# Two sequences in one loop: both attentions as one stream of 64 steps, all other work as items between them

## The chip, the cores and the metric

The kernel runs on one core of a Trainium2 chip. The metric is the device time of one launch, in microseconds (us). The core's engines run side by side, each through its own list of instructions in order, and wait for one another through semaphores: TensorE (PE: matrix products and transposes), VectorE (DVE), ScalarE (ACT: functions such as Exp and Gelu), GpSimd (POOL) and SyncE (SP, which issues most DMAs). PEld is the loading of PE's weights. A matrix product is written to PSUM, 8 banks of 128x512 fp32, and DVE or ACT has to read it from there before the bank is used again.

## What is computed

Two pre-norm transformer layers on 32 independent sequences of 512 tokens with 256 channels. Layer 0 has causal attention (16 heads of 16) on queries and keys that pass two low-rank products, rope and Gelu, and then a mixture of four experts with a top-2 router and a short convolution. Layer 1 has plain attention and then a pattern network, whose first product (2048 patterns, Gelu, a sum over the tokens) is needed from every sequence before the rest of that network can run once for all.

```python
x = L0_attn_x                                    # (32, 512, 256)
x = x + _L0_attn_ref(_layernorm(x), ...)         # causal, 16 heads
x = x + _L0_ffn_ref(_layernorm(x), ...)          # router, 4 experts, convolution
x = x + _L1_attn_ref(_layernorm(x), ...)         # not causal
x = x + _L1_ffn_ref(_layernorm(x), ...)          # gelu(x @ patterns.T).mean(tokens), top-k ...
```

## The kernel before

One loop of 32 passes (`Fori(0, B)`), one sequence in each, and behind it the pattern network. Everything that must be exact is a product of three fp32r terms (high x high, high x low, low x high); `product`, L960, emits them. A pass goes through its stages one after the other on every engine: norm 0, the projections c, qc, kc, qr, qs, kr, ks and v, attention 0, output projection, norm 1, the experts (`g`, `u`, `d` for e = 0 to 3), norm 2, qk and v, attention 1, output projection, norm 3.

Attention runs on heads in pairs (the two heads of a pair sit in rows 0 to 63 and 64 to 127 of `q_stack` and `k_stack`). An item `s` is one 128-row block of scores of a pair (L992, mask L996), of which DVE takes the negative row maxima (L741). An item `m` turns a group of maxima into rows (PE L1058, ACT copy L594) and SP writes them by two 8 KB DMAs into two more rows of `q_stack` (L500). An item `t` computes the same scores transposed, with the maxima subtracted by these rows (L1009, mask L1013), and ACT takes Exp of them into `probs` (L603). An item `pv` weighs the values (L1026) into `o_bank`. Four keys blocks kt x two pairs jp make a group; there are eight groups, four in each layer: 64 `t` and 64 `s` in a pass. `n` normalizes (PE L1075, DVE L759, L762), `y` turns back (PE L1084, ACT L588, DVE L770).

`q_stack` and `k_stack` are filled from DRAM: the projections are stored to `qk_dram` and read back in another shape by 12 DMAs for each half of the heads (SP, L484 and L491), since this moves rows between partitions. PE waits for them at the head of each attention.

The order inside attention is a list, `attention_items(layer)`: 8 + LEAD = 16 `s` first, then in turn two `t`, one `pv` and two `s`. The 16 Gelu products `f` of the pattern network (L1037, ACT L568; each 128 patterns x 512 tokens, of the sequence before, whose transposed norm 3 lies in `xt3`) are put at fixed places where PE would wait (`FILL_PLACES`). Seven PSUM banks are one ring, used in order by everything, `s` and `t` taking two banks each; the eighth is `o_bank`. All waits are counts on semaphores.

The router (L862 to L885) is a chain of 21 small DVE instructions, each waiting for the last. The convolution is 18 POOL instructions (L539).

Of the kernel before, what the change touches and what calls it, by code (L numbers as in the profile page):

```python
# [42 lines left out]
def _cols(n):  # L43
# [30 lines left out]
BANKS = 7  # L74

FILL_PLACES = (("start", 1), ("stack0", 2), ("max0", 1), ("end0", 1), ("norm1", 2), ("router", 1), ("norm2", 2), ("stack1", 2),  # L80
               ("max1", 1), ("end1", 1), ("norm3", 2))
FILL = {}
for _place, _n in FILL_PLACES:
    _at = sum(len(r) for r in FILL.values())
    FILL[_place] = range(_at, _at + _n)
assert sum(_n for _, _n in FILL_PLACES) == FT


M0_AT = 1
M_AT = 1  # L90
LEAD = 8
PER_UNIT = 2


def attention_items(layer):

    s = [("s", hf, pr, qt) for hf in range(2) for pr in range(PAIRS) for qt in range(TT)]
    group = 2 * TT
    units = [(hf, g, kt) for hf in range(2) for g in range(2) for kt in range(TT)]
    fills = [("f", n) for n in FILL[f"max{layer}"]]  # L100
    gap = (group + LEAD) // (len(fills) + 1)
    items = []
    for n in range(group + LEAD):
        items.append(s[n])
        if n % gap == gap - 1 and fills:
            items.append(fills.pop(0))
        if n == group + M0_AT:
            items.append(("m", 0, 0))
    done = group + LEAD
    for n, u in enumerate(units):  # L110
        items += [("t", *u, jp) for jp in range(2)]
        if n:
            items.append(("pv", *units[n - 1]))
        items += s[done:done + PER_UNIT]
        done += PER_UNIT
        if n % TT == M_AT and n + TT - M_AT < len(units):
            g = n // TT + 1
            assert done >= (g + 1) * group
            items.append(("m", g // 2, g % 2))
        if n % TT == 1 and n > TT:  # L120
            g = n // TT - 1
            items.append(("n", g // 2, g % 2))
        if n == 2 * TT + 3:
            items.append(("y", 0))
    items.append(("pv", *units[-1]))
    fills = [("f", n) for n in FILL[f"end{layer}"]]
    items += [("n", 1, 1), ("y", 1)] + fills
    return items


ITEMS = [attention_items(layer) for layer in range(2)]


def uses_of(layer, item):

    return [item if item[0] == "f" else (layer, *item)]


def ring_uses():

    def attention(layer):
        return [u for i in ITEMS[layer] if i[0] != "pv" for u in uses_of(layer, i)]

    def norm(n):
        return [("x", n, cc) for cc in range(CC)]

    def fill(place):
        return [("f", n) for n in FILL[place]]

    uses = fill("start") + norm(0) + [(n,) for n in ("c", "qc", "kc", "qr", "qs", "kr", "ks")]  # L150
    uses += [("v", 0, i) for i in range(2)] + fill("stack0")
    uses += attention(0) + [("o", 0, i) for i in range(2)]
    uses += fill("norm1") + norm(1) + [("logits",)]
    for e in range(NEXP):
        uses += [("g", e)] + [("router",)] * (e == 0) + [("u", e)]
        if e == 2:
            uses += fill("router")
        if e:
            uses += [("d", e - 1, i) for i in range(2)]
    uses += [("d", NEXP - 1, i) for i in range(2)] + [("conv", i) for i in range(2)]  # L160
    uses += fill("norm2") + norm(2) + [("qk", hf, n) for hf in range(2) for n in range(2)] + [("v", 1, i) for i in range(2)]
    uses += fill("stack1")
    uses += attention(1) + [("o", 1, i) for i in range(2)]
    uses += fill("norm3") + norm(3)
    return uses
# [4 lines left out]


def width_of(use):
    return 2 if kind_of(use) in ("s", "t") else 1
# [10 lines left out]
RING = ring_uses()  # L184
# [3 lines left out]
_at = 0  # L188
for _u in RING:
    if _at + width_of(_u) > BANKS:  # L190
        _at = 0
    PLACE[_u] = _at
    _at = (_at + width_of(_u)) % BANKS
READ_BY = {who: [u for u in RING if reader_of(u) == who] for who in ("act", "dve")}
# [20 lines left out]
class Signal:  # L215
# [3 lines left out]
    def __init__(self, sem, per_sequence, step=1, ahead=1):  # L219
        self.sem, self.per, self.step, self.ahead = sem, per_sequence, step, ahead  # L220
# [6 lines left out]
def build(nc, x, wpack, wff, cpack, rpack, rope, piw_t, pv, oiw_t, op, out):  # L227
    with ExitStack() as top:
        def sem(name):
            return top.enter_context(nc.semaphore(name))  # L230

        def keep(name, shape, dt=F32):
            return top.enter_context(nc.sbuf_tensor(name, shape, dt))


        acts_sum = keep("acts_sum", [P, FT, B + 1])
        ident = keep("ident", [P, P])
        build_layers(nc, top, sem, acts_sum, ident, x, wpack, wff, cpack, rpack, rope, out)
# [1245 lines left out]
```

## Time and profile before

| | |
|---|---|
| three timed runs | 9321.11 us median (9282.85 to 9336.9) |
| the profiled execution, its own time | 9302.3 us |
| its span, first to last instruction | 9300.1 us |
| mean granted TensorE clock | 0.786 of full speed |
| PE, PEld, DVE, ACT, POOL busy | 7019.5, 3608.9, 4810.1, 3243.1, 1055.8 us |
| bytes moved by DMA | 435.23 MB |

The profile is read in this order: the busy time of each engine over the loop, which says how much work there is; the same by stage, which says whether the engines work at the same time; the waits of PE, by what ended them; and then single instructions in the timeline, from whose start times the cost of one is taken. The granted clock is 1.00 (2.4 GHz) or 0.50 (1.2 GHz) at any moment, and a mean over a stretch says how much of it was at each.

### The profile page before, as it was taken

To read this page: it belongs to the slowest core of one execution; us is meant where nothing else is said; L and a number is where in the kernel's file an instruction comes from. 1 tells how busy PE (TensorE), PEld (TensorE's weight loads), DVE (VectorE), ACT (ScalarE), POOL (GpSimd) and SP (SyncE) were. 2 spreads that over 40 slices of the span, in tenths; PEclk is the share of its full clock that TensorE was granted. 3 is DMA by queue.
4 is the path that set the end of the run, shared out by engine and by line. 5 is a ranking of instruction groups with operands and counts; after the bars stand their busy time and mean duration, and the time that the engine had idled before them with its cause. 6 is when DMAs were issued, how large, how long until landed. Compare 5 with 4: busy or idle time off the path is not lost. (4 is left out here: it accounts for less than half of the span.)

```text
span 9300.1 us, 108864 instructions
## 1 busy us (share of the span) xinstructions
PE 7019.5 (75%) x34801; PEld 3608.9 (39%) x34801; DVE 4810.1 (52%) x8206; ACT 3243.1 (35%) x5029; POOL 1055.8 (11%) x820
## 2 busy tenths in 40 slices
PE   6887787787777878877777887787887778788612
PEld 3433444443443444344444344444434444443300
DVE  4445555454554545455554445455445555454577
ACT  2433332434334334333333333332333343343300
POOL 1101111110111111011111101111101111110100
PEclk8777877888788778778878778787778887887855
DMA  3122212212221221221222122122122212212203
GB/s 80 30 49 51 44 33 51 42 37 51 49 51 29 49 47 32 49 51 37 42 49 47 33 49 51 30 48 51 29 49 51 51 29 49 49 31 49 71 27 126
DMA packets 270818, 435.23 MB, mean 47 GB/s; under 512 B 32288, under 2 KB 101408, under 8 KB 269600
## 3 DMA queue, kind: packets, MB, share of 16 engines
q1 hardware_dynamic: 253216, 409.78, 22.2%
q10 hardware_dynamic: 16896, 16.78, 0.5%
q8 instruction: 353, 5.78, 0.3%
q14 instruction: 353, 2.89, 0.1%
HBM read 254.46 MB, written 167.77 MB: 45 GB/s over the span
## 5 line engine op out<-in xcount | busy, mean ns | idle before, releaser
L741 DVE TENSOR_REDUCE neg_max<-ring 128x2 f32<-128x1024 f32 (+3 forms) x2048 | 2013.1, 1020 | 1664.8 <-PE ring L996 987.0
L603 ACT ACTIVATE probs<-ring 128x1024 f32<-128x1024 f32 (+3 forms) x2048 | 1717.0, 866 | 1141.3 <-PE ring L1013 718.1
L992 PE MATMUL ring<-k_stack,q_stack 48*128 48x512 f32 (+3 forms) x4096 | 1114.2, 573 | 579.0 <-DMA k_stack<-qk_dram 415.5
L1037 PE MATMUL ring<-xt,wf 128*128 128x512 f32 x2048 | 1115.8, 686 | 190.6 <-issue 152.3
L1026 PE MATMUL o_bank<-probs,values 128*32 128x512 f32 (+3 forms) x8192 | 1095.1, 613 | 82.8 <-ACT heads L610 44.4
L1009 PE MATMUL ring<-q_stack,k_stack 50*128 50x512 f32 (+3 forms) x4096 | 1001.0, 506 | 192.6 <-DVE neg_max L741 185.1
L992 PEld LDWEIGHTS ring<-k_stack,q_stack 48*128 48x128 f32 x4096 | 476.3, 245 | 1461.1 <-issue 938.1
L520 POOL TENSOR_TENSOR rstd<-var_eps,half_neg 128x4 f32<-128x4 f32 x128 | 130.2, 1017 | 7045.7 <-DVE var_eps L697 7045.7
L568 ACT ACTIVATE ring<-ring 128x512 f32<-128x512 f32 x512 | 298.2, 582 | 1620.0 <-PE ring L1037 1618.9
L1009 PEld LDWEIGHTS ring<-q_stack,k_stack 50*128 50x128 f32 x4096 | 427.2, 215 | 700.2 <-DVE neg_max L741 380.5
L960 PE MATMUL ring<-xt_hi,wh 128*128 128x512 f32 (+1 forms) x1152 | 533.6, 463 | 209.6 <-DVE xt_lo L708 209.6
L1037 PEld LDWEIGHTS ring<-xt,wf 128*128 128x128 f32 x2048 | 420.6, 220 | 597.3 <-issue 527.4
L960 PE MATMUL ring<-wh,qk 128*128 128x256 f32 x1024 | 259.4, 333 | 342.5 <-DVE qk L841 342.4
L960 PE MATMUL ring<-xt_lo,wh 128*128 128x512 f32 (+1 forms) x1152 | 514.5, 447 | 0.0
L960 PE MATMUL ring<-xt_hi,wl 128*128 128x512 f32 (+1 forms) x1152 | 509.5, 442 | 0.0
L759 DVE RECIPROCAL recips<-ring 128x16 f32<-128x16 f32 x256 | 65.6, 256 | 814.8 <-PE ring L1075 814.8
L996 PE MATMUL ring<-mask_q,identb 128*128 128x128 bf16 x2048 | 367.5, 276 | 0.0
L960 PEld LDWEIGHTS ring<-xt_hi,wh 128*128 128x128 f32 (+1 forms) x1152 | 250.6, 218 | 300.3 <-DVE xt_lo L708 165.1
L960 PEld LDWEIGHTS ring<-wh,qk 128*128 128x128 f32 x1024 | 203.8, 231 | 386.3 <-DVE xr L897 309.8
L1013 PE MATMUL ring<-mask_k,identb 128*128 128x128 bf16 x2048 | 343.6, 259 | 0.0
L1026 PEld LDWEIGHTS o_bank<-probs,values 128*32 128x32 f32 x8192 | 176.7, 117 | 362.3 <-ACT probs L603 248.5
L594 ACT ACTIVATE comp_hi<-ring 8x512 fp32r<-8x512 f32 x256 | 150.3, 587 | 475.4 <-PE ring L1058 474.5
(174 smaller groups left out, 8767.4 us busy)
## 6 DMA issues: line engine op xcount, KB each, us to landing
qk_dram<-qk SPq DMA_DIRECT2D x256, 512.0 KB, 4.0
q_stack<-qk_dram SPq DMA_DIRECT2D x768, 128.0 KB, 4.5
k_stack<-qk_dram SPq DMA_DIRECT2D x768, 128.0 KB, 7.1
x_in<-in_x ACTq DMA_DIRECT2D x32, 512.0 KB, 3.3
out<-xr SPq DMA_DIRECT2D x32, 512.0 KB, 2.9
tiles<-out SPq DMA_DIRECT2D x32, 512.0 KB, 8.1
out<-tiles SPq DMA_DIRECT2D x32, 512.0 KB, 7.8
q_stack<-comp_hi SPq DMA_DIRECT2D x512, 8.0 KB
```

The lines of the kernel that those rows point to most:

```text
L520: nc.gpsimd.tensor_tensor(rstd[:, :], var_eps[:, :], half_neg[:, :], ALU.pow)\
L568: nc.scalar.activation(bank(use), bank(use), ACT.Gelu, accum_out=acts_sum[:, n, bass.ds(b, 1)]).then_inc(freed(use), 1)
L594: nc.scalar.activation(max_rows_sb, bank(use)[0:8, :], ACT.Copy).then_inc(freed(use), 1)
L603: nc.scalar.activation(probs[:, n % 2, 2 * jp:2 * jp + 2, q0:S], pair(use)[:, :, q0:S], ACT.Exp, scale=SCALE).then_inc(freed(use), 1)
L741: nc.vector.tensor_reduce(neg_max[:, hf, g, qt, :, at], pair(use)[:, :, 0:keys], AX.X, ALU.max, negate=True).then_inc(freed(use), 1)
L960: last = nc.tensor.matmul(dst, l, r, start=n == 0, stop=n == len(terms) - 1)
L992: last = nc.tensor.matmul(pair(use)[:, side, 0:keys], q_stack[r, hf, pr, qt * P:(qt + 1) * P], k_stack[r, hf, pr, 0:keys], start=True, sto ...
L996: last = nc.tensor.matmul(pair(use)[:, side, qt * P:keys], identb[:, :], mask_q[:, :], start=False, stop=True)
L1009: last = nc.tensor.matmul(pair(use)[:, side, q0:S], k_stack[r, hf, pr, kt * P:(kt + 1) * P], q_stack[r, hf, pr, q0:S], start=True, stop=no ...
L1013: last = nc.tensor.matmul(pair(use)[:, side, q0:q0 + P], identb[:, :], mask_k[:, :], start=False, stop=True)
L1026: last = nc.tensor.matmul(o_bank[32 * j:32 * j + 32, q0:S], values[:, kt, h * VW:h * VW + 32], probs[:, n % 2, j, q0:S], start=kt == 0, st ...
L1037: last = nc.tensor.matmul(bank(use), wf[:, cc, n * P:(n + 1) * P], xt3[:, cc, :], start=cc == 0, stop=cc == CC - 1)
```

## The change

The loop makes 34 passes ("turns"), `TURNS = B + BEHIND - 1`. In turn b attention 0 belongs to sequence b - 1, attention 1 to sequence b - 2, the loading, norm 0 and the projections to sequence b, and the end (output, norm 3) to sequence b - 3. What runs in the first two and the last two turns for sequences that don't exist is computed all the same, from zeros or from sequences already done, and overwritten or put into columns that nothing reads. A piece behind the loop finishes the last sequence.

All engines walk one list, `ORDER`. Its frame is 64 steps; in step k stand the `t` of place k and the `s` that is ten places ahead (`LEAD = 10`, around the end of the turn into the next), every second step a `pv`, and at set steps `m`, `n`, `h` (the copy of `o_bank`) and `load` (the 12 DMAs of a half). The first 32 steps are attention 0, the last 32 attention 1. All other work, 85 items in two lists with a weight each (`REST`), is dealt out over the steps of its half by weight: in the first half the end of layer 1, norm 2, qk, norm 3, norm 0 and the projections; in the second v, the end of attention 0, norm 1, the router, the experts and the convolution. The Gelu products are eight items `fills` of two.

The seven banks are split: 0 to 3 for `t` and `s` alone, which alternate, so that `t` always has banks 0 and 1 and `s` banks 2 and 3; 4 to 6 for everything else. `q_stack` is reloaded for the other layer as soon as the last `t` of a half is through. `qk_dram` has a part for each layer, `values` too; the experts have a tile `moe` of their own instead of `probs`; the residual of a sequence goes through DRAM (`res_dram`) for part of the turn, and x is loaded twice. The arithmetic of a sequence is the same.

```diff
-BANKS = 7
-FILL_PLACES = (("start", 1), ("stack0", 2), ("max0", 1), ("end0", 1), ("norm1", 2), ("router", 1), ("norm2", 2), ("stack1", 2),
...
-LEAD = 8
-PER_UNIT = 2
...
+RING_BANKS = {"att": range(0, 4), "rest": range(4, 7)}
...
+BEHIND = 3
+TURNS = B + BEHIND - 1
+STEPS = 2 * 2 * 2 * TT * 2
+LEAD = 10
+NORMS = (2, 3, 0, 1)
...
+def step_of(k):
+
+    return ("t", k // 32, k % 32 // 16, k % 16 // 8, k % 8 // 2, k % 2)
...
+def lead_of(k):
+
+    s = (k + LEAD) % STEPS
+    return ("s", s // 32, s % 32 // 16, s % 16 // 4, s % 4)
...
+       (("xr_load",), 0), (("fills", 0), 4), (("stats", 0), 2), (("var", 0), 3), (("fills", 1), 4), (("xh", 0), 3),
...
+     (("hid", 0), 2), (("fills", 3), 4), (("route",), 4), (("g", 1), 2), (("u", 1), 3), (("down", 0), 3), (("hid", 1), 2),
...
+        marks.setdefault((8 * G - 2) % STEPS, []).append(("m", lay, hf, g))
+        marks.setdefault((8 * G + 9) % STEPS, []).append(("h", lay, hf, g))
+        marks.setdefault((8 * G + 11) % STEPS, []).append(("n", lay, hf, g))
+        if G % 2 == 0:
+
+            marks.setdefault((8 * G + 16) % STEPS, []).append(("load", 1 - lay, hf))
...
+        for k in range(32 * half, 32 * half + 32):
+            items += [step_of(k), lead_of(k)]
+            if k % 2 == 0:
+                u = (k // 2 - 1) % 32
+                items.append(("pv", *group_of(u // TT), u % TT))
+            items += marks.get(k, [])
+            while left and said + left[0][1] / 2 <= total * (k % 32 + 1) / 32:
+                said += left[0][1]
+                items.append(left.pop(0)[0])
...
+    _r = ring_of(_u)
+    PLACE[_u] = RING_BANKS[_r][_next[_r]]
+    _next[_r] = (_next[_r] + width_of(_u)) % len(RING_BANKS[_r])
...
+            with pe.Fori(0, TURNS) as b:
```

Where it shows, on PE, in the middle of attention 0. Before, the items of attention stand alone (`mask_k` closes a `t`, `mask_q` an `s`):

```order
L1009 MATMUL ring<-q_stack,k_stack 128x512 x2
L1013 MATMUL ring<-mask_k,identb 128x128 x2
L450 REGISTER_ALU
L1009 MATMUL ring<-q_stack,k_stack 128x512 x2
L1013 MATMUL ring<-mask_k,identb 128x128 x2
L450 REGISTER_ALU
L992 MATMUL ring<-k_stack,q_stack 128x128 x2
L996 MATMUL ring<-mask_q,identb 128x128 x2
```

In the change, at step 20, a `t` (L1078), an `s` (L1060), a `pv` (L1009) and then two Gelu products (L1032) before the next `t`:

```order
L1078 MATMUL ring<-q_stack,k_stack 128x256 x2
L1082 MATMUL ring<-mask_k,identb 128x128 x2
L449 REGISTER_ALU
L1060 MATMUL ring<-k_stack,q_stack 128x384 x2
L1064 MATMUL ring<-mask_q,identb 128x128 x2
L1009 MATMUL o_bank<-probs,values 32x384 x4
L449 REGISTER_ALU
L1032 MATMUL ring<-xt3,wf 128x512 x2
L449 REGISTER_ALU
L1032 MATMUL ring<-xt3,wf 128x512 x2
L449 REGISTER_ALU
L1078 MATMUL ring<-q_stack,k_stack 128x256 x2
```

The Gelu products moved from between the stages to between two steps of attention. On ACT, before, at the head of attention 0 (L568 is Gelu, L603 Exp):

```order
L568 ISA
L568 ACTIVATE ring,acts_sum<-ring 128x512
L443 REGISTER_ALU
L450 ISA
L594 ACTIVATE comp_hi<-ring 8x512
L443 REGISTER_ALU
L603 ACT_TABLE_LOAD
L603 ACTIVATE probs<-ring 128x1024
L443 REGISTER_ALU
L603 ACTIVATE probs<-ring 128x1024
```

and in the change, at steps 20 and 21 (L687 is Gelu, L655 Exp):

```order
L655 ACTIVATE probs<-ring 128x2x256
L468 REGISTER_ALU
L687 ISA
L687 ACT_TABLE_LOAD
L687 ACTIVATE ring,acts_sum<-ring 128x512
L468 REGISTER_ALU
L687 ISA
L687 ACTIVATE ring,acts_sum<-ring 128x512
L468 REGISTER_ALU
L655 ACT_TABLE_LOAD
L655 ACTIVATE probs<-ring 128x2x256
```

Each pair of Gelus now stands between two Exps and has a table load on either side: 25 loads in a turn, 5 in a pass before. On DVE, before, the router (L862 and on) comes after the first expert's hidden products (L831 to L841):

```order
L831 SCALAR_TENSOR_TENSOR probs<-probs,ring 128x512
L443 REGISTER_ALU
L450 REGISTER_ALU
L837 TENSOR_TENSOR probs<-probs,ring 128x512
L841 TENSOR_TENSOR qk<-probs,qk 128x512
L450 REGISTER_ALU
L862 TENSOR_SCALAR r_score<-r_tanh 128x32
```

and in the change, at step 45, after the maxima of step 45 (L828) and the split of a group's maxima (L752, L754):

```order
L828 TENSOR_REDUCE neg_max<-ring 128x2
L449 REGISTER_ALU
L468 REGISTER_ALU
L752 CAST max_parts<-neg_max 128x8x2
L754 TENSOR_TENSOR max_parts<-neg_max,max_parts 128x8x2
L449 REGISTER_ALU
L792 TENSOR_SCALAR r_score<-r_tanh 128x32
L449 ISA
L793 TENSOR_TENSOR r_rank<-r_score,rows 128x32
```

The whole router stands in one piece between the maxima of steps 45 and 46, so that PE's scores of step 46 keep their two banks until it is through.

## Rows read from the trace of the kernel before

**Rows 1.** The page's first part: busy us, share of the span, instructions.
```profile
PE 7019.5 (75%) x34801; PEld 3608.9 (39%) x34801; DVE 4810.1 (52%) x8206; ACT 3243.1 (35%) x5029; POOL 1055.8 (11%) x820
```
**Rows 2.** Windows: stretch, us, busy us of each engine (instructions), granted clock, DMA share, GB/s.
```profile
34.40:8490.00 8455.60, 6673.83 (x33419) 3445.05 (x33420) 4266.87 (x7629) 3122.17 (x4833) 1003.40 (x776) 0.80 0.23 44
...
4235.00:4282.00 47.00, 32.11 (x144) 23.18 (x143) 33.83 (x71) 12.57 (x29) 25.47 (x21) 0.89 0.04 12
...
4308.00:4372.00 64.00, 51.59 (x280) 18.11 (x278) 40.61 (x47) 37.10 (x43) 0.00 (x0) 0.85 0.19 27
```
**Rows 3.** Waits over the span: who for whom, us in total, times, longest us.
```profile
PE ring L992 <- DMA k_stack<-qk_dram: 415.5, 64, 8.3
...
PE ring L960 <- DVE xt_lo L708: 209.6, 96, 3.2
...
PE ring L1037 <- issue: 152.3, 31, 5.2
```
**Rows 4.** Windows: attention 0 of two sequences, and 36 us inside the first.
```profile
4149.10:4223.90 74.80, 73.52 (x403) 31.38 (x402) 30.00 (x47) 27.78 (x42) 0.00 (x0) 0.63 0.18 28
4423.30:4483.30 60.00, 58.27 (x404) 26.79 (x402) 29.51 (x47) 27.09 (x42) 0.00 (x0) 0.86 0.22 35
...
4168.00:4204.00 36.00, 36.00 (x182) 14.73 (x180) 11.65 (x18) 10.88 (x17) 0.00 (x0) 0.50 0.01 2
```
**Rows 5.** Timeline of PE: start us, us, engine, line, op, tiles, count [idle before].
```profile
4134.22 0.39 PE L960 MATMUL ring<-xt_lo,wh 128*128 128x512 f32 x1
4134.45 0.40 PE L960 MATMUL ring<-xt_hi,wl 128*128 128x512 f32 x1
...
4138.87 3.60 PE L1037 MATMUL ring<-xt,wf 128*128 128x512 f32 x8
...
4163.95 0.44 PE L992 MATMUL ring<-k_stack,q_stack 48*128 48x384 f32 x2 [0.53 <-DVE neg_max L741]
...
4164.53 0.50 PE L992 MATMUL ring<-k_stack,q_stack 48*128 48x512 f32 x2
...
4170.21 1.93 PE L1026 MATMUL o_bank<-probs,values 128*32 128x512 f32 x8
4172.08 0.69 PE L992 MATMUL ring<-k_stack,q_stack 48*128 48x384 f32 x2
...
4359.36 0.73 PE L1009 MATMUL ring<-q_stack,k_stack 50*128 50x512 f32 x4
4360.02 1.06 PE L1026 MATMUL o_bank<-probs,values 128*32 128x512 f32 x8
4361.02 0.73 PE L1009 MATMUL ring<-q_stack,k_stack 50*128 50x512 f32 x4
```
**Rows 6.** Timeline of ACT at the head of a pass.
```profile
4119.46 1.28 ACT L568 ACT_TABLE_LOAD   x1 [7.61 <-PE ring L1037]
4120.76 0.58 ACT L568 ACTIVATE ring<-ring 128x512 f32<-128x512 f32 x1
4121.25 0.19 ACT L568 ACTIVATION_READ_ACCUMULATOR ring<-ring  x1
```
**Rows 7.** Timeline of DVE: the first and the last of the router's instructions.
```profile
4248.05 1.01 DVE L862 TENSOR_SCALAR r_score<-r_tanh 128x32 f32<-128x32 f32 x1
...
4258.00 1.24 DVE L885 TENSOR_SCALAR cw<-cw 128x16 f32<-128x16 f32 x1
```
**Rows 8.** Groups by line: busy us, mean ns of one, idle before and what ended it.
```profile
L741 DVE TENSOR_REDUCE neg_max<-ring 128x2 f32<-128x1024 f32 (+3 forms) x2048 | 2013.1, 1020 | 1664.8 <-PE ring L996 987.0 <-PE ring L992 656.2
```
**Rows 9.** Timeline: SP issues the two DMAs of one group's maxima.
```profile
4359.73 1.27 SPq L500 DMA_DIRECT2D q_stack<-comp_hi  x2
```
**Rows 10.** The page's last part: a DMA's size and median us from issue to landing.
```profile
out<-xr SPq DMA_DIRECT2D x32, 512.0 KB, 2.9
```
**Rows 11.** Timeline of PE: the loop's first product, and the first behind the loop.
```profile
27.55 3.78 PE L1037 MATMUL ring<-xt,wf 128*128 128x512 f32 x4 [27.55 <-DVE first_step L681]
...
8764.62 29.40 PE L1192 MATMUL ring<-xt,wf 128*128 128x512 f32 x64 [1.57 <-PEq L1182]
```

More of the change, by code:

```diff
@@ L131 @@
[L131 to L165, printed above, removed]
@@ new lines, in order @@
+def order():
+    marks = {}
+    for G in range(8):
+        lay, hf, g = group_of(G)
+        marks.setdefault((8 * G - 2) % STEPS, []).append(("m", lay, hf, g))
[3 more added lines that the diff above has]
+            marks.setdefault((8 * G + 16) % STEPS, []).append(("load", 1 - lay, hf))
+    items = []
+    for half, rest in enumerate(REST):
+        total, said, left = sum(w for _, w in rest), 0.0, list(rest)
+        for k in range(32 * half, 32 * half + 32):
[7 more added lines that the diff above has]
+                items.append(left.pop(0)[0])
+        items += [i for i, _ in left]
+    return items
@@ new lines, with uses_of @@
+ORDER = order()
+assert len(set(ORDER)) == len(ORDER)
+AT = {i: n for n, i in enumerate(ORDER)}
+assert AT["n", 1, 1, 1] < AT["y", 1, 1] and AT["y", 1, 1] < AT["n", 0, 0, 0]
+assert AT["n", 0, 1, 1] < AT["y", 0, 1] and AT["y", 0, 1] < AT["n", 1, 0, 0] and AT["pv", 0, 1, 1, 3] < AT["v", 0, 0]
+def uses_of(item):
+    kind, *i = item
+    if kind in ("t", "s", "m", "n", "y"):
+        return [(i[0], kind, *i[1:])]
+    if kind == "turn":
+        return [("x", *i, cc) for cc in range(CC)]
+    if kind == "fills":
+        return [("f", 2 * i[0] + n) for n in range(2)]
+    if kind == "down":
+        return [("d", *i, n) for n in range(2)]
+    if kind == "conv":
+        return [("conv", n) for n in range(2)]
+    if kind in ("o", "v", "c", "qc", "kc", "qr", "qs", "kr", "ks", "logits", "g", "router", "u", "qk"):
+        return [item]
+    return []
@@ L671, in _ @@
                             .then_inc(qk_hi_made.sem, 1)
[L672 to L676 removed]
         @block.vector
         def _(dve):
[L680 to L682 removed]
+            with dve.Fori(0, TURNS) as b:
@@ new lines, in product, with weight, xt @@
+        def product(dst, lhs, rhs):
+            terms = [(l[i], r[k]) for l, r in zip(lhs, rhs) for i, k in ((0, 0), (0, 1), (1, 0))]
+            for n, (l, r) in enumerate(terms):
+                last = nc.tensor.matmul(dst, l, r, start=n == 0, stop=n == len(terms) - 1)
+            return last
+        def weight(at, n):
+            return wh[:, at:at + n], wl[:, at:at + n]
+        def xt(cc, t=None):
+            s = slice(0, S) if t is None else slice(t * P, (t + 1) * P)
+            return xt_hi[:, cc, s], xt_lo[:, cc, s]
@@ new lines, in weigh @@
+        def weigh(layer, hf, g, kt):
+            q0 = span(layer == 0, kt)
+            u = (4 * layer + 2 * hf + g) * TT + kt
+            for j in range(4):
+                h = HH * hf + 4 * g + j
+                last = nc.tensor.matmul(o_bank[32 * j:32 * j + 32, q0:S], values[:, layer, kt, h * VW:h * VW + 32],
+                                        probs[:, u % 2, j, q0:S], start=kt == 0, stop=kt == TT - 1,
+                                        skip_group_check=True)
+            return last
```

1451 lines of the change are left out of this document (758 added, 693 removed), and 3 rows, old and new, of the table REST.

## The prediction

> **What bounds the kernel now.** I read the busy times first [rows 1]: no engine is full, PE comes nearest with 75%. The windows say how that average comes about [rows 2]. From the first transposes of the first pass to those of the last are 31 passes of 8455.6/31 = 272.8 us, with 215.3 us of PE, 137.6 of DVE and 100.7 of ACT in each. In the expert stage DVE is busy for 33.8 of 47 us and PE for 32.1; in attention 1 PE for 51.6 of 64: the engines take turns. PE's waits name the hand-overs [rows 3]: 415.5 us for the q and k stacks (64 times), 209.6 us for `xt_lo`, 152.3 us at the loop's turn (4.9 us a pass). Together PE waits 57.5 us a pass.
>
> The second part is PE's own speed. The mean granted clock of the loop is 0.80, so 40% of it went at 1.2 GHz. Attention 0, with the same 404 instructions, took 74.8 us at a mean of 0.63 and 60.0 us at 0.86 [rows 4]. The low level stays on although PE doesn't rest: 36.0 of 36 us busy, all at 0.50, after a wait for DMA at the head of the stage. So a pass is PE work at a mixed clock plus waits that follow one another, and a gain can come from filling the waits and from a higher clock.
>
> **What a turn holds, for PE at the full clock.** Costs are start to start [rows 5]. A 512-column product takes 0.23 us (4134.22 to 4134.45); there are 114 of these and 132 of half the length: 180 x 0.23 = 41 us. Two Gelu products take 3.6 us with their drain, 1.75 each: 16 make 28. A `pv` takes 1.00 us (4360.02 to 4361.02); 16 full ones and 16 that shrink to about a third make 27. Two unmasked `t` take 0.66: 64 items of 0.33 make 21. A masked `s` of three blocks takes 0.58; taking 0.54 as the mean of the four lengths, 64 make 35. Some 128 transposes at about 0.12 (an estimate: a quarter product is 0.06, fp32 takes two passes) make 15. Sum 167 us. At half clock a `pv` takes 1.87 (4170.21 to 4172.08), so 1 us at the low level does some 0.55 us of this work.
>
> **What is added per turn.** DVE keeps its 138 us and ACT gets 20 more table loads: at 1.28 us [rows 6], 26 us, so 127. Both lie under PE's 167. PE is the nearest bound, and the waits that are left are those which one item ahead doesn't cover: with one pair of banks each for `t` and `s`, PE can be one step ahead of ACT and DVE and no more. An average step is 167/64 = 2.6 us of PE.
>
> - Loop turn: 4.9 us [rows 3], unchanged: 5.
> - Eight `fills`. From the end of the second product ACT still needs (load 1.28 and first Gelu 0.77 having run from the end of the first, 1.75 earlier [rows 6]) 0.3 + 0.77 for the Gelus, 1.28 for the load, 1.0 for Exp and some 0.2 of hand-over, 3.6 us, before PE may write the `t` after next. In between PE has one `t`, one `s` and what stands in that step: in five of the eight cases 0.7 to 2 us. Sum over the eight: 14 us. Bounds 0 (ACT would have to be ahead) and 8 x 2.9 = 23.
> - Lone Gelus (c, qc, kc, and the two on rope): the same chain, two of the four groups without cover: 5 us.
> - Router. It takes 4248.05 to 4259.24, 11.2 us [rows 7], in one piece. Behind it on DVE waits the reduce of step 46 and behind that PE, whose `s` of step 47 needs the banks. From the `s` of step 45 on DVE needs two reduces of 1.0 us [rows 8], some 0.6 for a split of maxima and hand-overs, and the router, 13.8 us; PE has 3.8 us of other work meanwhile (two `t`, one `s`, `pv`, `m`, a product `g`): stall 10 us. Before, PE had the experts' products beside it.
> - Maxima. From `m` in step 8G - 2 to the `t` of step 8G lie a copy of 0.6, two issues of 1.27 us [rows 9] and a landing. No row has the landing of 8 KB; above it is 2.9 us, that of 512 KB [rows 10], below it nothing. PE has 1.8 to 5.6 us to do meanwhile. With the upper end the eight stalls sum to 16 us, with the lower to 3. I take 8, between the two, since an 8 KB transfer is neither free nor a 512 KB one.
> - Hand-overs of the 85 small items (transposes to copy to low part to product). Before, the three waits for `xt_lo` cost 209.6/96 = 2.2 us each [rows 3]; a turn has about a dozen such links. With nothing between they would cost 26 us, with all covered by the steps dealt in between 0; the dealing puts about one step between, so I take 12, and 2 more for steps 29 to 39, where DVE has the larger sum.
> - Stack loads: PE waited 415.5/64 = 6.5 us for each [rows 3]; now a load has six steps (some 20 us) before its first `s`. I cost it at nothing; if that cover were gone it would be 4 x 6.5 = 26 us.
> - Clock. I expect 0.92 instead of 0.80, since the waits at which it fell (stacks, norms) are gone and dense products stand in every few steps. 16% of the turn at the low level costs 37 x 0.45 = 17 us of PE work, of which I take half as falling into stretches where PE waits anyway: 8. Bounds 0 and, at the old clock of 0.80, 0.4 x 230 x 0.45 = 41.
>
> Sum: 167 + 5 + 14 + 5 + 10 + 8 + 14 + 8 = 231; I use 230 us a turn against 272.8.
>
> The Trainium skill has a rule that speaks against this order: "ScalarE: Activation LUTs", section "Table sets: the hidden batching unit", asks that functions of one table set be done together, and "What ACT_TABLE_LOAD costs" puts a switch at 2.66 us, a drain included. Here the Gelu starts 0.02 us after its load's end (4119.46 + 1.28 = 4120.74 against 4120.76 [rows 6]), no drain seen; by the page's price the 20 loads would be an estimated 53 us of ACT instead of 26.
>
> **Outside the loop.** Before: 27.6 us to the first product, and from the end of the last pass (8764.6) to the end 535.5 us [rows 11]. The rest, 32 passes, fills the span. The change adds memsets and one 1 MB store ahead (about 10 us) and the end of the last sequence behind (one `pv`, transposes, projection, norm 3, each waiting for the last; an estimate of 20 us). Sum 27.6 + 535.5 + 30 = 593. **Forecast: 593 + 34 x 230 = 8413 us**, against the profiled 9302, which is 0.2% under the median of 9321. The two extra turns alone cost 460 us. Break-even is (9302 - 593)/34 = 256 us a turn.
>
> **Rivals.**
> 1. *The clock stays low (slower).* The low level held for 36 us of full PE work [rows 4]; the new stalls (router 10 us, Gelus) are such as it fell at before. If it is low for the old 40%, PE loses 41 instead of 8: 263 us a turn, 593 + 34 x 263 = **9535**. It decides from a loss of 34 us, a mean clock of 0.83. Against it: the 4423.30 row shows attention itself at 0.86 when it starts well, and products now stand among its items. Chance 0.10.
> 2. *The hand-overs are hardly covered.* In-order DVE and ACT wait at each small item while a `t` or `s` behind it is ready. At the upper end (26 us and 23 for `fills`): 230 + 12 + 9 = 251, **9130**; with the maxima's upper end too 259, 9400. Chance 0.15, of which 0.05 on the slower side and 0.03 within 0.5%.
> 3. *Stalls overlap each other.* DVE's and ACT's excess often fall in the same steps, so the terms don't add. With half of the 14 + 5 + 8 + 14 gone: 210, **7733**; with the clock at 1.00 besides, 202, 7461. For it: ACT's 127 and DVE's 138 leave both idle for 40%. Chance 0.17.
> 4. *A switch of tables costs ACT more than its load.* If ACT stood empty for as long again as a load takes (1.28 us [rows 6]) on both sides of 12 groups, that would be 31 us on the path: 261, **9467**. The traced 0.02 us between load and Gelu speaks against it: 0.02. The Trainium skill's drain, on the page named above, is this case.
>
> **How the numbers follow.** My forecast (218 to 245 us a turn, 8005 to 8923) has 0.56, case 3 0.17, case 2 0.15, case 1 0.10, case 4 0.02. The range goes from 7500 (203 us) to 9450 (260 us), which leaves out half of case 1 and 4, the worst of case 2 and the end of case 3, together under 0.2. A measurement of this kernel can tell about 0.5% from no change. Faster: 0.56 + 0.17 + 0.07 of case 2 = 0.80; same: 0.03 of case 2 and 0.01 of case 1 = 0.04; slower: 0.05 + 0.09 + 0.02 = 0.16.
>
> **What would show it.** A turn of about 230 us; PE busy share in the loop above 78%, mean clock above 0.9; PE's waits for the stacks gone; its waits led by Exp (behind Gelus) and by the maxima's reduce, one of 8 to 12 us behind the router in each turn; 25 table loads of 1.28 us a turn. I am wrong in mechanism if the clock is near 0.8, if waits for the stacks or for the maxima's DMA lead, or if DVE is busy above 80%.

## The result and the profile after

The changed kernel takes 8904.44 us (median of 4 runs, 8818.29 to 8913.96) against 9328.52 us before: ratio 0.954 (95% interval 0.949 to 0.959). The sign of the forecast was right, its size was not: 8413 us was forecast, so of some 890 us of expected gain about 400 came. The profiled execution has a span of 8908.9 us.

The page's busy line and the row of the granted clock, in tenths over 40 slices:

```profile
PE 7302.5 (82%) x37009; PEld 3710.9 (42%) x37009; DVE 4927.3 (55%) x8724; ACT 4300.2 (48%) x6027; POOL 1116.2 (13%) x876
...
PEclk8888888888888888888888888888889888887855
```

PE's timeline at the loop's first `t`, at that of the last turn, and at the first `pv` behind the loop:

```profile
39.62 0.80 PE L1078 MATMUL ring<-q_stack,k_stack 50*128 50x512 f32 x2 [39.62 <-PEq L492]
...
8133.20 0.79 PE L1078 MATMUL ring<-q_stack,k_stack 50*128 50x512 f32 x2 [2.60 <-ACT probs L655]
...
8379.93 1.07 PE L1009 MATMUL o_bank<-probs,values 128*32 128x512 f32 x8 [2.86 <-PEq L1197]
```

A turn is (8133.20 - 39.62)/33 = 245.3 us, where 230 were forecast; outside the loop stand 8908.9 - 34 x 245.3, some 570 us, where 593 were forecast. So the miss lies in the turn: 15 us x 34.

Windows of the kernel after (stretch, us, busy us of PE, PEld, DVE, ACT and POOL with their instructions, granted clock, DMA share, GB/s): 28 turns; steps 0 to 7 of one turn and of the next; a stretch of steps 0 to 5 and one of steps 8 and 9 of another turn.

```profile
1020.81:7884.05 6863.24, 5902.22 (x30184) 3006.45 (x30184) 3715.14 (x6888) 3523.22 (x4928) 897.96 (x700) 0.84 0.26 55
...
6430.65:6459.35 28.70, 26.87 (x146) 14.85 (x146) 16.02 (x36) 10.14 (x15) 3.37 (x2) 0.64 0.35 49
6673.57:6696.40 22.83, 20.26 (x144) 11.03 (x144) 15.61 (x36) 10.08 (x15) 3.38 (x2) 0.93 0.36 57
...
4217.42:4234.60 17.18, 16.88 (x78) 7.34 (x71) 9.30 (x24) 6.12 (x9) 3.37 (x2) 0.50 0.42 57
...
4244.73:4254.97 10.24, 10.24 (x39) 6.24 (x38) 2.93 (x3) 3.85 (x5) 0.00 (x0) 0.50 0.23 86
```

Of a turn of 6863.24/28 = 245.1 us PE is busy for 5902.22/28 = 210.8 and waits for 34.3. In the kernel before it was 215.3 and 57.5 of 272.8 [rows 2]. So the gain a turn came from waits (23 us less); PE's busy time fell by 4.5 us only, since the clock rose from 0.80 to 0.84 and not to the 0.92 that was expected. The two windows of steps 0 to 7 are the plainest row of all: the same instructions, 22.83 us at a mean clock of 0.93 and 28.70 us at 0.64.

PE's waits after (who for whom, us in total, times, longest):

```profile
PE ring L1078 <- ACT probs L655: 691.8, 513, 2.7
...
PE ring L1060 <- DVE neg_max L828: 170.3, 201, 4.3
PE ring L1078 <- DMA q_stack<-max_rows_sb: 119.1, 70, 2.1
PE ring L1021 <- DVE merged L845: 94.5, 34, 2.8
```

The waits for the stacks and for `xt_lo` [rows 3] are gone. What is left is led by Exp, 20 us a turn.

How the level falls and comes back, in PE's timeline (start, us, line, tiles, [idle before and its end]). The `t` of step 8 waits for the maxima's DMA, with narrow transposes and 128-column blocks of attention ahead of it; then the products `qk`:

```profile
4244.32 0.50 PE L1078 MATMUL ring<-q_stack,k_stack 50*128 50x512 f32 x2 [1.53 <-DMA q_stack<-max_rows_sb]
...
4247.63 0.63 PE L993 MATMUL ring<-xt_hi,wl 128*128 128x512 f32 x1
4248.06 0.63 PE L993 MATMUL ring<-xt_hi,wh 128*128 128x512 f32 x1
...
4255.20 0.40 PE L993 MATMUL ring<-xt_hi,wh 128*128 128x512 f32 x1
4255.44 0.40 PE L993 MATMUL ring<-xt_lo,wh 128*128 128x512 f32 x1
```

At 0.50 a 512-column product takes 0.43 us (4247.63 to 4248.06), at 1.00 it takes 0.24 (4255.20 to 4255.44). The window 4244.73 to 4254.97 is at 0.50 throughout although PE is busy in all of it, and from 4217.42 to 4234.60 it is busy for 16.88 of 17.18 us, at 0.50. In most of these places the order is the same: PE waits some 1 to 3 us, the level falls, stays down through the attention items and comes back while a row of dense products runs (`o` in step 5, `qk` in steps 8 and 9, `fills` and `c` in steps 16 to 26). Such falls stand in nearly every one of the 28 turns behind the waits ahead of the `t` of steps 0, 8, 16, 18, 22, 26, 40 and 46, and behind those in steps 35 and 47. The order is not a rule without exceptions. In step 40 (the level is 0.50 from 4367.61 to 4371.02) it came back behind a `pv` and transposes alone, and the waits of 1.17 and 1.15 us ahead of the `t` of steps 30 and 56 (4333.17 and 4432.61) were followed by no fall:

```profile
4366.88 0.49 PE L1078 MATMUL ring<-q_stack,k_stack 50*128 50x512 f32 x2 [1.94 <-DMA q_stack<-max_rows_sb]
...
4369.40 1.86 PE L1126 MATMUL ring<-ident,xh 128*128 128x128 f32 x8
```

### The profile page after: what moved, and what is told of

It reads as the page before. It is cut to its first block and busy times, and to the rows that moved or that the text cites. A ratio compares the mean times of both kernels' runs of the same rounds, so it can differ in the third digit from the quotient of the medians.

```text
span 8908.9 us, 117527 instructions
## 1 busy us (share of the span) xinstructions
PE 7302.5 (82%) x37009; PEld 3710.9 (42%) x37009; DVE 4927.3 (55%) x8724; ACT 4300.2 (48%) x6027; POOL 1116.2 (13%) x876
## 5 line engine op out<-in xcount | busy, mean ns | idle before, releaser
L828 DVE TENSOR_REDUCE neg_max<-ring 128x2 f32<-128x1024 f32 (+3 forms) x2176 | 2220.7, 1021 | 2432.8 <-PE ring L1064 1579.0
L655 ACT ACTIVATE probs<-ring 128x1024 f32<-128x1024 f32 (+3 forms) x2176 | 1876.3, 862 | 1920.5 <-PE ring L1078 996.8
L1078 PE MATMUL ring<-q_stack,k_stack 50*128 50x512 f32 (+3 forms) x4352 | 1112.0, 507 | 888.8 <-ACT probs L655 691.8
L1009 PE MATMUL o_bank<-probs,values 128*32 128x512 f32 (+3 forms) x8712 | 1234.5, 645 | 2.9 <-PEq L1197 2.9
L1032 PE MATMUL ring<-xt,wf 128*128 128x512 f32 x2240 | 1184.0, 677 | 0.7 <-ACT xt L1240 0.7
L1060 PE MATMUL ring<-k_stack,q_stack 48*128 48x512 f32 (+3 forms) x4352 | 1032.5, 471 | 179.5 <-DVE neg_max L828 170.3
L1078 PEld LDWEIGHTS ring<-q_stack,k_stack 50*128 50x128 f32 x4352 | 452.4, 204 | 1742.3 <-ACT probs L655 896.0
L1032 PEld LDWEIGHTS ring<-xt,wf 128*128 128x128 f32 x2240 | 466.9, 220 | 684.3 <-issue 567.7
L687 ACT ACT_TABLE_LOAD x272 | 349.0, 1283 | 757.2 <-PE ring L1032 757.2
L993 PE MATMUL ring<-xt_hi,wh 128*128 128x512 f32 x1224 | 604.0, 493 | 39.6 <-ACT probs L655 39.6
L1060 PEld LDWEIGHTS ring<-k_stack,q_stack 48*128 48x128 f32 x4352 | 462.2, 209 | 414.8 <-DVE neg_max L828 277.4
L655 ACT ACT_TABLE_LOAD x442 | 567.1, 1283 | 54.6 <-PEq L492 39.4
L993 PE MATMUL ring<-xt_lo,wh 128*128 128x512 f32 x1224 | 545.1, 445 | 0.0
L993 PE MATMUL ring<-xt_hi,wl 128*128 128x512 f32 x1224 | 539.3, 441 | 0.0
L623 POOL TENSOR_TENSOR full<-full,cols 128x512 f32<-128x512 f32 (+3 forms) x340 | 355.5, 1046 | 26.7
L993 PEld LDWEIGHTS ring<-xt_hi,wh 128*128 128x128 f32 x1224 | 261.6, 214 | 221.8 <-ACT probs L655 110.4
L671 ACT ACTIVATE max_rows_sb<-ring 8x512 fp32r<-8x512 f32 x272 | 159.0, 584 | 364.6 <-PE ring L1098 364.6
L687 ACT ACTIVATE ring<-ring 128x512 f32<-128x512 f32 x544 | 318.5, 586 | 4.3 <-PE ring L1032 1.3
```

Of the source, the lines that this page charges most:

```text
L623: nc.gpsimd.tensor_tensor(out_, in0, in1, how).then_inc(conv_step.sem, 1)
L655: nc.scalar.activation(probs[:, u % 2, 2 * jp:2 * jp + 2, q0:S], pair(use)[:, :, q0:S], ACT.Exp, scale=SCALE).then_inc(freed(use), 1)
L687: nc.scalar.activation(bank(use), bank(use), ACT.Gelu, accum_out=acts_sum[:, use[1], bass.ds(b, 1)]).then_inc(freed(use), 1)
L828: nc.vector.tensor_reduce(neg_max[:, hf, g, qt, :, at], pair(use)[:, :, 0:keys], AX.X, ALU.max, negate=True).then_inc(freed(use), 1)
L993: last = nc.tensor.matmul(dst, l, r, start=n == 0, stop=n == len(terms) - 1)
L1009: last = nc.tensor.matmul(o_bank[32 * j:32 * j + 32, q0:S], values[:, layer, kt, h * VW:h * VW + 32], probs[:, u % 2, j, q0:S], start=kt = ...
```

## Experiments

**Keep PE busy where it waits, and the control.** If the clock is the term that failed, PE work that nobody needs, put into the waits, must make the kernel faster. These products stand in `ORDER` ahead of the item named in the table, read constants and write a bank that the next small item overwrites. The table adds up to 83 a turn, and the trace has as many, (32509 - 30184)/28 = 83; the expectation counts 77.

```diff
+KEEP = {("t", 64): 8, ("t", 8): 5, ("t", 16): 4, ("t", 18): 7, ("t", 22): 6, ("t", 26): 5, ("t", 28): 3, ("t", 30): 3,
+        ("t", 34): 3, ("t", 35): 6, ("y", 0, 1): 8, ("t", 40): 6, ("t", 46): 8, ("s", 47): 8, ("s", 14): 3}
+                    if kind == "keep":
...
+                        wait_free(pe, b, use, ahead=0 if later else 1)
+                        for _ in range(KEEP[tuple(i) if i[1] else i[0]]):
+                            nc.tensor.matmul(bank(use), wh[:, 0:P], wh[:, 0:S], start=True, stop=True)
```

> On the changed kernel, unaltered but for 77 extra products a turn (wh x wh, 128x128 by 512 columns, fp32r) that PE does where it now waits, most of them just ahead of a `t` that waits for Exp; they write a bank that the next small item overwrites, so the result is unchanged. At 0.23 us each they are 18 us of work put into 33 us of traced idle time a turn. Theory A, the clock is the term that failed: the level falls to 1.2 GHz behind these waits and PE then works at half speed for about a third of the turn; with PE kept busy it stays up. The granted clock of the loop goes from 0.84 to 0.93 or more and the turn from 245 to 215-230 us, 7900 to 8400 us in all. Theory B, the chains through ACT and DVE set the pace and the low clock only fills time that would be waited otherwise: the clock rises, PE's waits grow by as much, the turn stays within 4 us of 245, or grows by the 18 us.

Measured: 8351.53 us, ratio to the kernel before 0.900 (0.897 to 0.902), 6% under the changed kernel. The same step 8 in its timeline, and the window of 28 turns:

```profile
3262.90 1.40 PE L1068 MATMUL ring<-wh 128*128 128x512 f32 x5
3264.68 0.49 PE L1097 MATMUL ring<-q_stack,k_stack 50*128 50x512 f32 x2 [0.38 <-DMA q_stack<-max_rows_sb]
...
3267.08 0.39 PE L1006 MATMUL ring<-xt_hi,wh 128*128 128x512 f32 x1
3267.31 0.39 PE L1006 MATMUL ring<-xt_lo,wh 128*128 128x512 f32 x1
```

```profile
949.07:7351.43 6402.36, 5883.11 (x32509) 3154.59 (x32509) 3714.77 (x6888) 3515.42 (x4929) 899.42 (x700) 0.94 0.28 59
```

The five extra products take the wait from 1.53 to 0.38 us, the level doesn't fall, and `qk` goes at 0.23 us a product. The turn is 6402.36/28 = 228.7 us at a clock of 0.94: with the clock that the prediction had asked for, its 230 us are there. That the sum comes out so closely is in part luck, since two other terms were off by 7.5 and by 11 us in opposite directions (see the account below).

> The control to the first of these runs: the same 77 extra products a turn (wh x wh, 512 columns), but in steps 10 to 13 and 31 to 32 (seven at each of eleven places), where the trace shows PE at the full clock with hardly a wait, not at the waits behind which the clock falls. Theory A (what helped was that PE did not rest where the level falls): the 18 us are added, less 2 us of waits behind them, so the turn is 258 to 263 us, 9340 to 9510 in all, the clock of the loop about 0.85 since more of a longer turn is at the full level. Theory B (any extra product work raises the mean clock and so pays for itself): 8500 to 8900.

The control has the same edit with seven extra products at each of eleven other places, 77 a turn. Measured: 9498.53 us, ratio 1.023 (1.017 to 1.029), 6.7% over the changed kernel.

```profile
1096.21:8478.05 7381.84, 6447.07 (x32340) 3401.33 (x32340) 3712.82 (x6888) 3531.45 (x4928) 899.36 (x700) 0.84 0.24 51
```

The turn is 263.6 us, 18.5 longer, at the old 0.84. So it is not the extra work but its place: 77 products cost 18.5 us where PE doesn't rest, and 83 bring 16.4 where it does. What was not tried is to fill the same waits with narrow blocks or transposes. So it stays open whether the rest itself lets the level fall, or the lack of dense products next to the attention items.

**The whole price of the clock.** Two longer tables of extra products, one of 141 products a turn together with the router in four pieces (below), one of 154 with nothing else changed (most of the added ones stand behind the undivided router).

```diff
-KEEP = {("t", 64): 8, ("t", 8): 5, ("t", 16): 4, ...
+KEEP = {("t", 64): 16, ("s", 2): 4, ("t", 2): 2, ("t", 8): 7, ("t", 16): 5, ("t", 18): 9, ("t", 22): 8, ("t", 24): 6, ...
```

> Extra products at all the waits of the turn (141, 32 us), those of the first of these runs made longer where a wait and a fall of the clock were left (16 ahead of step 0, and new ones in steps 2, 24, 39, 41, 50, 54, 56, 60 and 62), and the router in its four pieces. Theory A: the clock of the loop comes to 0.98 or more, which shows PE's work at the full clock: busy time less the 30 us of extra products; if the 167 us of the prediction were right the turn would be 167 + 32 + what waits are left, some 210 us, 7700; with work of some 184 us, as the two traces so far give by extrapolation, 215 to 225 us, 7880 to 8220. Theory B (the chains through ACT and DVE are near): no shorter than 228 us, 8300 or more, with waits for Exp grown.

> The changed kernel with the router in one piece as it was, and extra products at all its waits as in e6_keep2 (154 a turn; ten ahead of step 46 and 14 ahead of the scores of step 47 for the waits behind the router). Against the changed kernel only the clock differs, so that the difference of the turns is the whole price of the low clock, all else being as in the change. Theory A, by the traces so far: 217 us with the router in pieces, and 4 us more in steps 44 to 47 for the one piece: 220 to 223 us a turn, 7980 to 8180 in all, 22 to 25 us a turn for the clock where the prediction had 8. If the router's pieces were worth nothing at the full clock: 217 us, 7960.

Measured: 7965.43 us, ratio 0.859 (0.855 to 0.864), and 8061.63 us, 0.866 (0.862 to 0.870). The first is 10.5% under the changed kernel, the fastest here of those that leave nothing out. The window of 28 turns of the first; then, for the one with the clock alone changed, the window of everything and that of its extra products:

```profile
911.85:6996.47 6084.62, 5990.80 (x34132) 3308.55 (x34133) 3726.31 (x6888) 3518.98 (x4929) 901.81 (x700) 1.00 0.29 62
```

```profile
918.21:7074.65 6156.44, 6053.75 (x34496) 3369.73 (x34497) 3708.59 (x6888) 3516.25 (x4929) 900.46 (x700) 1.00 0.29 62
...
918.21:7074.65 6156.44, 1169.07 (x4312) 761.00 (x4312) 1.00 0.29 62
```

At the full clock the turn of the unaltered order is 6156.44/28 = 219.9 us, so the low level cost 245.1 - 219.9 = 25.2 us a turn, or a little more, since extra products that outlast a wait are in the 219.9. PE's own work at the full clock is (6053.75 - 1169.07)/28 = 174.5 us.

**What sets the 217 us.** The table of the fastest kernel, each entry cut to about two thirds; and, separately, that kernel without the switches of ACT's tables in the `fills`.

> The kernel of e6_keep2 with its extra products cut to about two thirds at each place (93 a turn instead of 141, some 11 us less at 0.23 us each). It asks what now sets the turn of 217 us. Theory A (the extra products themselves are on the path where they are more than the waits, and fewer still hold the level): clock 0.97 or more and the turn 206 to 214 us, 7600 to 7850 in all. Theory B (the chains through ACT and DVE are reached): the clock stays, PE waits again for what was cut, the turn is within 3 us of 217, 7860 to 8060. Theory C (too few to hold the level): clock 0.93 or less, 220 us or more, 8070 to 8400.

Measured: 8027.05 us, ratio 0.861 (0.857 to 0.866) by its own runs of the kernel before. Steps 8 to 63 of one turn, all instructions and then the extra products alone, with 141 a turn and with 93:

```profile
3111.12:3305.57 194.45, 191.99 (x1064) 105.32 (x1064) 117.27 (x211) 116.48 (x162) 28.85 (x23) 1.00 0.27 63
...
3111.12:3305.57 194.45, 35.10 (x129) 22.52 (x128) 1.00 0.27 63
```

```profile
3144.15:3338.51 194.36, 182.62 (x1018) 97.28 (x1019) 117.28 (x211) 116.00 (x162) 28.85 (x23) 1.00 0.29 63
...
3144.15:3338.51 194.36, 25.01 (x84) 14.49 (x84) 1.00 0.29 63
```

Ten us less of extra work, and the same 194.4 us: PE simply waits 9 us more. Over the whole run its waits for Exp lead again (39.0 us with 141 a turn):

```profile
PE ring L1102 <- ACT probs L668: 199.3, 396, 0.9
```

So in steps 8 to 63 the pace at the full clock is not PE's; it is that of the hand-overs through ACT and DVE (theory B), of which Exp is the largest. No run parted them. The two us by which the mean turn is longer lie in steps 0 to 7, where 93 were too few in some turns (clock 0.86).

> e6_keep2 with the Gelu of the eight `fills` as a Copy with the same sum (the second layer's input sums are then not the reference's): 16 table loads a turn fewer, at a held clock. Together with e2_nogelu it parts the 11 us that these switches cost a turn into waits and clock. Theory A (half of the 11 us was the clock's, the rest Exp behind Gelu and load): since the extra products fill most of these waits they stay on the path where ACT no longer is: the turn is 3 to 8 us shorter than 217, 7690 to 7860. Theory B (ACT's chain is the pace at the full clock, as e9_keep3 says): 9 to 14 us shorter, 7490 to 7690. If the extra products alone set the pace: within 2 us of 217.

Measured: 7958.33 us, 0.854 (0.848 to 0.859), a turn of 217.5 us: no change. This run doesn't tell what it was made for. The extra products had been sized to the waits behind the `fills`; with those gone they stand on the path themselves: PE is busy for 5991.80 of the 6090.43 us of 28 turns. What the turn would be without the switches and with extra products sized anew was not tried.

**The fills.** The only edit is `ACT.Gelu` to `ACT.Copy` in the reading of the `fills`.

> The Gelu of the eight `fills` is a Copy with the same sum of its elements (so the second layer's input sums are not the reference's): the 16 products and the readings stay, 16 of the turn's table loads go. It measures the term for the fills, which the prediction put at 14 us a turn. Theory A: the traced waits ahead of the `t` behind a fill are 0.9 to 2.0 us each, 11 us a turn, and five of the clock's falls stand behind them; without the switches the turn is 11 to 20 us shorter, 8230 to 8530 us. Theory B (ACT's chain is the pace of the turn): the 16 loads of 1.28 us and more go, 20 to 30 us a turn, 7900 to 8220. If a switch costs nothing beyond what is covered: 8850 to 8900.

Measured: 8525.99 us, 0.918 (0.915 to 0.921).

```profile
975.73:7521.62 6545.89, 5697.61 (x30184) 2939.57 (x30184) 3695.21 (x6889) 2941.06 (x4480) 897.77 (x700) 0.86 0.27 58
```

The turn is 233.8 us, 11.3 shorter, and of these 4.0 are waits and 7.3 PE's own time at a clock of 0.86 instead of 0.84. The Trainium skill's rule to batch by table set ("ScalarE: Activation LUTs", section "Table sets: the hidden batching unit") agrees in its sign with these 11 us.

**The router.** Left out (with a memset in its place), and in four pieces behind the reduces of steps 43, 45, 46 and 47:

```diff
-     (("hid", 0), 2), (("fills", 3), 4), (("route",), 4), (("g", 1), 2), (("u", 1), 3), (("down", 0), 3),
+     (("hid", 0), 2), (("route", 0), 0), (("fills", 3), 4), (("route", 1), 4), (("g", 1), 2), (("route", 2), 0),
+     (("u", 1), 3), (("route", 3), 0), (("down", 0), 3),
```

> The 19 steps of the router on DVE are left out, a memset of its weights to 1/8 stands for them (so the experts are weighted wrongly). It measures the term for the router, which the prediction put at 10 us a turn. The trace has two waits behind it, 2.7 and 2.7 us, and two low stretches of together about 10 us behind these. Theory A: 5.4 us of waits and some 4 us of clock go, the turn is 8 to 10 us shorter, 8560 to 8630 us. Theory B (the waits are the cost, the clock is not): 5.4 us, 8720. If DVE's pace held the turn in the second half: the whole 11 us, 8520.

> The router's steps in four pieces, behind the reduces of steps 43, 45, 46 and 47, instead of one run of 19 in step 45; nothing is left out and no other item moves. Theory A: each piece is 2.5 to 3 us of DVE in steps that have 1 to 3 us of DVE slack, so the two waits of 2.7 us shrink to some 1 to 2 us together and one of the two falls of the clock goes: 4 to 7 us a turn, 8660 to 8770 us. If DVE has no slack there, the wait only moves: 8880 to 8920. Slower if `down` of expert 0 now waits for the weights: 8950.

Measured: 8725.49 us, 0.938 (0.936 to 0.941), and 8700.7 us, 0.937 (0.934 to 0.940). Steps 0 to 7 of two turns of the second:

```profile
3591.06:3613.86 22.80, 20.23 (x144) 11.03 (x144) 15.61 (x36) 10.09 (x15) 3.38 (x2) 0.93 0.37 61
4063.97:4093.87 29.90, 28.07 (x144) 14.87 (x145) 15.97 (x36) 10.15 (x15) 3.36 (x2) 0.61 0.27 45
```

The router is worth 5 us a turn when it is left out. In pieces it seems worth 7, more than leaving it out, which can hardly be its own doing: the pieces run in steps 43 to 47, and some turns also begin at 0.93 in place of 0.61, 7 us apart as in the windows above. At the held clock, where such luck has little room, the kernel with the pieces is 219.9 - 217.3 = 2.6 us a turn faster. It also has 13 extra products fewer (3 us of PE work at 0.23 us each), so these 2.6 us are not shown to be the pieces' own.

**The split of the banks**, which is a part of the change, undone: one ring of seven banks for all. Then one ring of six, with the seventh bank for 119 extra products a turn and the router in pieces.

```diff
-RING_BANKS = {"att": range(0, 4), "rest": range(4, 7)}
+RING_BANKS = {"all": range(0, 7)}
```

> The banks are not split: all seven are one ring, used in the program's order as in the kernel before (a pair of banks is not broken over the end); all else is the changed kernel. Theory A (the split has its share in the gain): small items with slow readers hold back the `t` and `s` behind them, above all around the router, and the turn is 8 to 20 us longer: 9180 to 9600. Theory B (it doesn't matter, since in-order readers release in the same order): within 3 us, 8800 to 9000. Theory C (the split costs, since `t` has one pair only): waits for Exp, 20 us a turn now, shrink by half, 8400 to 8600.

> Six banks as one ring for everything, as in e7_onering (which had seven), and the seventh for extra products alone, 119 a turn at the places where e7_onering waited (and the router in four pieces). It asks whether the gain of the undivided ring, 10 us a turn, and that of the held clock, 28 us, add up. Theory A (the split costs waits, the low clock costs work, two things): the turn comes to 205 to 214 us, 7560 to 7850. Theory B (the undivided ring was faster because its waits fell better for the clock): no gain over 217 us, 7900 to 8100. Theory C (six banks are too few, small items hold up `t` and `s`): 222 us or more, 8120 and above.

Measured: 8550.14 us, 0.920 (0.914 to 0.926), and 8254.41 us, 0.885 (0.881 to 0.890). The first one's waits for Exp, ahead of `s` and of `t`, and its window; then the second one's window:

```profile
PE ring L1062 <- ACT probs L657: 247.0, 206, 1.8
...
PE ring L1080 <- ACT probs L657: 146.2, 102, 3.1
```

```profile
980.85:7575.34 6594.49, 5706.32 (x30184) 2925.73 (x30185) 3713.05 (x6889) 3495.12 (x4929) 898.37 (x700) 0.87 0.27 57
```

```profile
949.80:7287.50 6337.70, 5961.37 (x33518) 3221.18 (x33518) 3735.59 (x6888) 3508.17 (x4929) 899.59 (x700) 0.99 0.28 60
```

The split does not carry the gain; as the change stands, it costs. Undone, the turn is 235.5 us, 9.6 shorter: 2.6 us of waits and 7.0 of PE's own time at 0.87. With `t` tied to banks 0 and 1, PE waits for the Exp of the step before in each turn for 20 us; with seven banks in turn these waits are 12. The two gains don't add up: at a held clock the ring of six takes 226.3 us a turn, 9 more than the split banks. Whether that is due to six banks instead of seven, or to its extra products, was not parted.

**The kernel before, with extra products** at five of its waits: 26 ahead of each wait for the stacks, 9 ahead of each for `xt_lo`.

> The kernel before, with extra products (wh x wh, 512 columns) at five of its waits a pass: 26 ahead of each of the two waits for the stacks and 9 ahead of each of the three waits for the low part of x, 18 us of PE work in 29 us of waits. It asks whether the low clock cost the kernel before as much as the changed one. Theory A (level falls behind waits, in both kernels): its loop goes from 0.80 to 0.88 or more and a pass from 273 to 250-262 us, 8550 to 8950 in all. Theory B (in the kernel before the stages' chains of hand-overs were the cost): the clock rises but the passes stay within 4 us, 9150 to 9400.

Measured: 9142.54 us, 0.985 (0.980 to 0.990). The loop of 31 passes, and attention 0 of two sequences; then the wait for the stacks:

```profile
61.36:8384.04 8322.68, 7035.50 (x35869) 3772.63 (x35868) 4259.80 (x7626) 3128.33 (x4836) 1005.10 (x775) 0.84 0.22 44
2732.49:2806.21 73.72, 71.93 (x402) 30.79 (x402) 29.69 (x47) 27.59 (x41) 0.00 (x0) 0.65 0.19 30
2471.79:2529.86 58.07, 55.85 (x403) 25.89 (x402) 29.04 (x47) 26.84 (x41) 0.00 (x0) 0.91 0.22 36
```

```profile
PE ring L992 <- DMA k_stack<-qk_dram: 34.6, 44, 1.6
```

Both theories missed, the second one barely: the clock comes to 0.84, not 0.88, and a pass to 268.5 us, 4.3 less. The extra products fill the wait for the stacks (415.5 us before [rows 3], 34.6 now), yet attention 0 still runs at anything from 0.65 to 0.91. So the head of the stage was not the only place where that kernel lost the level. Here the changed order may help: in it dense products stand among the attention items, and its last eight steps (56 to 63), with `fills` in two of them, ran at 0.98 to 1.00 in each of the 28 turns. No run shows that the dense products are the reason.

## Why the prediction was wrong

The account of a turn, forecast and measured:

| | forecast, us | measured, us |
|---|---|---|
| PE's work at the full clock | 167 | 174.5 |
| waits at the full clock (loop turn, fills, Gelus, router, maxima, hand-overs) | 56 | 219.9 - 174.5 = 45.4 |
| the clock | 8 | 245.1 - 219.9 = 25.2 |
| turn | 231 | 245.1 |

- **The step that failed is the clock's term**: 8 us forecast, 25 measured. The price of a microsecond at the low level was right. PE's busy time grew by 210.8 - 174.5 = 36.3 us; at a mean clock of 0.84, 32% of 245 us or 78 us are low, so 0.46 us for each, where 0.45 was used. Two inputs were wrong. The mean clock was taken as 0.92 because the long waits of before would be gone; they are gone, but waits of 1 to 3 us, for Exp, the maxima and `merged`, stand in their place, and the level falls behind these as well, mostly to stay down until dense products come. And half of the loss was assumed to fall where PE waits anyway; 11 of 36 us did.
- **Rival 1** named this mechanism and its price (41 us at 0.80), with a chance of 0.10. Its time did not come about because the clock took 25 us and not 41, and because the waits were smaller than the sum had them.
- **PE's work** was 7.5 us too low. That it and the waits together missed by only 3 us is luck, since the waits missed to the other side.
- **The waits** were 11 us too high in sum, which is part of rival 3. The maxima's DMA costs 119.1/34 = 3.5 us (8 forecast). The loop's turn has no wait of its own: the first `t` of a turn waits 2.6 us for Exp (5 forecast). The router costs 5 us with its share of the clock (10 forecast): it takes 4390.04 to 4397.31, 7.3 us, here instead of 11.2 [rows 7], since less of it coincides with the convolution on POOL (last section), and PE waits twice behind it, 2.70 and 2.13 us in the turn shown below. The stacks cost nothing, as forecast.
- **Rival 2** is not borne out as a sum, but its place is: Exp leads the waits, and with the clock held the turn is paced by the hand-overs and not by PE.
- **Rival 4** is refuted: all 850 table loads of the loop took 1283 ns, 25 a turn as forecast, the Gelu starts 0.02 us after its load (4279.18 + 1.28 = 4280.46 against 4280.48), and the load for Exp 0.01 us after the instruction ahead of it (4281.58 + 0.19 = 4281.77 against 4281.78), so the drain that the Trainium skill puts beside a switch ("ScalarE: Activation LUTs", section "What ACT_TABLE_LOAD costs") is not seen here either. ACT behind `fills` 0:

```profile
4279.18 1.28 ACT L687 ACT_TABLE_LOAD   x1 [3.59 <-PE ring L1032]
4280.48 0.58 ACT L687 ACTIVATE ring<-ring 128x512 f32<-128x512 f32 x1
...
4281.58 0.19 ACT L687 ACTIVATION_READ_ACCUMULATOR ring<-ring  x1
4281.78 1.28 ACT L655 ACT_TABLE_LOAD   x1
4283.08 1.02 ACT L655 ACTIVATE probs<-ring 128x1024 f32<-128x1024 f32 x1
```

- **Signs named ahead.** PE busy above 78% of the loop (210.8 of 245.1 is 86%), stack waits gone, Exp in the lead: right. A clock above 0.9 and one wait of 8 to 12 us behind the router: wrong. PE around the router, and then the first and the last of the router's instructions on DVE:

```profile
4390.91 0.50 PE L1078 MATMUL ring<-q_stack,k_stack 50*128 50x512 f32 x2 [2.70 <-ACT probs L655]
...
4398.71 0.79 PE L1060 MATMUL ring<-k_stack,q_stack 48*128 48x512 f32 x2 [2.13 <-DVE neg_max L828]
```

```profile
4390.04 1.01 DVE L792 TENSOR_SCALAR r_score<-r_tanh 128x32 f32<-128x32 f32 x1
...
4397.14 0.17 DVE L815 TENSOR_SCALAR cw<-cw 128x16 f32<-128x16 f32 x1
```

## What to carry to other kernels

Cost the clock as a term of its own, from rows of this kernel at either level, and don't take a higher mean because long waits go: here the level fell behind waits of 1 to 3 us next to narrow work, and mostly came back only with the next dense products. Where PE has to wait anyway, products that nobody needs can shorten the whole (83 a turn took 16.4 us off it); put a control beside them, since about as many elsewhere only cost. And when an experiment moves the time by more than the thing it removes, look at the clock of the stages that it didn't touch.

## What was not expected of the hardware

- The same PE instructions of steps 0 to 7 took 22.83 us in one turn and 28.70 in the turn before it, by the level alone (0.93 and 0.64), within one execution and with the same program.
- The low level held for 17 us in which PE was busy for 98% of the time, with narrow attention items and transposes; it came back during the `o` products of step 5.
- The router's 21 small DVE instructions took 7.3 us against 11.2 before, most of them 0.17 to 0.19 us and four 0.7 to 1.0. The long ones coincide with the convolution on POOL: each of the four ends some 0.05 us after a POOL instruction ends (4392.95 + 0.69 = 4393.64 against 4392.50 + 1.09 = 4393.59), and once POOL is through, at 4394.98, the same instruction takes 0.19. In all 34 turns 132 of these 714 instructions took over 0.4 us, every one while POOL was busy; before, where POOL was busy beside the whole router, it was 294 of 672. No run moved the convolution to test it.

```profile
4392.95 0.69 DVE L801 TENSOR_TENSOR r_sel<-r_key,r_top 128x32 f32<-128x32 f32 x1
...
4395.52 0.19 DVE L801 TENSOR_TENSOR r_sel<-r_key,r_top 128x32 f32<-128x32 f32 x1
```

```profile
4392.50 1.09 POOL L623 TENSOR_TENSOR full<-full,cols 128x509 f32<-128x509 f32 x1
4393.66 1.32 POOL L623 TENSOR_TENSOR full<-full 128x509 f32<-128x509 f32 x1
```
